# GpSimd's scatters of expert results, held at every second step until TensorE has finished the output sums of the step three later

**Trace summary.** How to read it: one execution, slowest core, us unless ns; L and a number is a source line. 1 busy time by engine, 2 the same in 40 slices (tenths; PEclk the granted TensorE clock), 3 DMA queues, 4 the chain that set the end, 5 groups by cost and what they waited for, 6 DMA issues and landing times. The chain is left out here.

```text
span 1367.3 us, 30667 instructions
## 1 busy us (share of the span) xinstructions
PE 1136.7 (83%) x8007; PEld 1036.6 (76%) x8008; DVE 1017.2 (74%) x2357; ACT 800.9 (59%) x1489; POOL 823.8 (60%) x902
## 2 busy tenths in 40 slices
PE   7699999999999999999999742999999999990000
PEld 6588898888888878988888641999999999990000
DVE  3789878988988888889888577566666666650999
ACT  3468556756765685667566561777777777770000
POOL 1523667766866686677666666577777777772000
PEclk9799999999999999999999975899999999995555
DMA  6001112221212122121211548566666666539998
GB/s 219 0 16 32 57 50 83 71 78 43 89 62 74 50 74 74 47 85 63 84 53 66 225 165 239 174 203 207 204 198 203 202 204 194 169 111 317 412 413 332
DMA packets 119841, 192.82 MB, mean 141 GB/s; under 512 B 17378, under 2 KB 93420, under 8 KB 118384
## 3 DMA queue, kind: packets, MB, share of 16 engines
q1 hardware_dynamic: 82672, 114.03, 25.9%
q0 software_dynamic: 26112, 67.68, 13.6%
q10 hardware_dynamic: 11008, 10.52, 2.3%
HBM read 101.09 MB, written 95.26 MB: 144 GB/s over the span
## 5 line engine op out<-in xcount | busy, mean ns | idle before, releaser
L1503 POOL DMA_INDIRECT expert_rows<-y,dest x288 | 286.8, 996 | 105.5 <-issue 84.0
L1405 PE MATMUL ps<-xt_hi,keys 128*128 128x128 f32 x1152 | 224.4, 281 | 0.0
L1405 PEld LDWEIGHTS ps<-xt_hi,keys 128*128 128x128 f32 x1152 | 189.2, 195 | 0.0
L1478 DVE TENSOR_TENSOR xt_lo<-ps,xt_hi 128x512 fp32r<-128x512 f32 x144 | 99.6, 692 | 109.3 <-ACT xt_hi L1434 107.1
L1218 POOL DMA_INDIRECT lists<-rows_even,slot x128 | 150.2, 1173 | 36.1 <-issue 34.9
L1218 POOL DMA_INDIRECT lists<-rows_odd,slot x128 | 144.6, 1129 | 38.5 <-issue 36.3
L1405 PE MATMUL ps<-xt_lo,keys 128*128 128x128 f32 x576 | 159.8, 277 | 0.0
L611 PE MATMUL ps<-wv_hi,k_hi 128*128 128x256 f32 x512 | 147.5, 288 | 1.9 <-DVE k_lo L919 1.9
L613 PE MATMUL ps<-wv_lo,k_hi 128*128 128x256 f32 x512 | 144.8, 283 | 0.0
L615 PE MATMUL ps<-wv_hi,k_lo 128*128 128x256 f32 x512 | 144.7, 283 | 0.0
L1559 DVE SCALAR_TENSOR_TENSOR resid<-ye,gates,resid 128x256 f32 (+1 forms) x256 | 101.7, 477 | 33.8 <-DMA ye<-expert_rows 33.3
(11 more groups left out here) (216 smaller groups left out, 3491.9 us busy)
## 6 DMA issues: line engine op xcount, KB each, us to landing
xr<-lists SPq DMA_DIRECT2D x288, 130.0 KB
ye<-expert_rows SPq DMA_DIRECT2D x32, 1024.0 KB, 21.2
x_sb<-in_x SPq DMA_DIRECT2D x16, 512.0 KB, 3.8
residual<-xp SPq DMA_DIRECT2D x16, 512.0 KB, 4.6
experts_raw<-in_expert_in SPq DMA_DIRECT2D x8, 1024.0 KB, 16.6
resid<-residual SPq DMA_DIRECT2D x4, 2048.0 KB, 16.3
out_dram<-resid ACTq DMA_DIRECT2D x32, 256.0 KB, 8.5
expert_rows<-y,dest POOLq DMA_INDIRECT x288
```

Source lines behind the costliest of these rows:

```text
L1405: mm = pe.matmul(ps[:, H + q % HBANKS, c], keys[:, q, s, half, k * DE:(k + 1) * DE], m[:, q, k, c], start=n == 0, stop=n == 3 * KD - 1)
L1478: dve.tensor_tensor(xt_lo[:, q].rearrange("p k b -> p (k b)"), ps[:, XT + q, :], xt_hi[:, q].rearrange("p k b -> p (k b)").bitcast(F32), A ...
L1503: pool.indirect_dma_start(expert_rows, bass.IndirectOffsetOnAxis(ap=dest[:, r, s:s + 1], axis=0), y[:, r, s, :], None, bounds_check=OUT_RO ...
```

**Timings so far.**

| | before |
|---|---|
| time, median of 3 runs | 1373.15 us (1372.38 to 1373.18) |
| time of the profiled execution | 1369.26 us |
| its span in the profile | 1367.3 us |
| mean granted TensorE clock | 0.919 of full speed |
| TensorE matmul busy | 1136.7 us (83%) |
| VectorE busy | 1017.2 us (74%) |
| GpSimd busy | 823.8 us (60%) |
| ScalarE busy | 800.9 us (59%) |

**Task.**

```python
sel_val, sel_idx = jax.lax.top_k(sigmoid(xt @ expert_sel.T), 4)
gate_full = zeros_like(gates).at[arange(N)[:, None], sel_idx].set(sel_val)
scores = relu(einsum('nd,edf->nef', xt, keys)) * gate_full[:, :, None]
out = einsum('nef,efv->nv', scores, values)
return x + out
```

**Modification.** At each step with an even number, GpSimd waits, beside the copy of this step's sums and the destinations, until TensorE's counter of finished output sums (`y_done`) stands at the step's number plus four, which is the end of the sums of the step three later. The last steps wait for the counter's end, 144. GpSimd's loop is now written out, with the last ring of 8 steps outside of the hardware loop.

```diff
+    HELD_STEPS, HOLD = 2, 4
...
     def on_gpsimd(pool):
         def step(i, r, ring):
             settled_on(pool, ycopy_ready, i + 1, dest_ready)
+            if r % HELD_STEPS == 0:
+                ahead = i + HOLD
+                settled_on(pool, y_done, min(ahead, NSTEPS) if isinstance(ahead, int) else ahead)
             for s in range(SUB):
                 pool.indirect_dma_start(
                     expert_rows, bass.IndirectOffsetOnAxis(ap=dest[:, r, s:s + 1], axis=0), y[:, r, s, :],
                     None, bounds_check=OUT_ROWS - 1, oob_is_err=False).then_inc(sent[r], 16)
 
-        loop(pool, step)
+        for i in range(RING):
+            step(i, i, 0)
+        with pool.Fori(1, NSTEPS // RING - 1) as ring:
+            for r in range(RING):
+                step(RING * ring + r, r, ring)
+        for i in range(NSTEPS - RING, NSTEPS):
+            step(i, i % RING, i // RING)
         pool.wait_ge(last_scattered, 16 * J * TOPK)
```

**Effect.** Change in run time: +0.48%.

The changed kernel takes 1379.09 us (1377.51 to 1380.22, 10 runs) against 1372.38 us (1368.55 to 1374.23, 10 runs): a ratio of 1.0048, 95% interval 1.0038 to 1.0058, so 6.7 us slower.

The account below looks back on a forecast made before the run. The prediction took TensorE and GpSimd to run almost without a gap in the expert part, which ends when the last scatters land. About half of a 6.7 us later end, 3.4 us, gave 1376.5 us, between 1370 and 1385.

Parts of the forecast that it names:

- "slower" as the likeliest outcome: For the whole kernel's time, chances of 0.48 for slower, 0.30 for the same and 0.22 for faster.
- TensorE's steps should stay as they are: Expert part: steps stay about 2.6 us, as VectorE's wait for scatters eight steps back keeps some microseconds in hand.
- The end of the expert part: Last scatters, held for later sums, end at 1246.3 against 1239.6, 6.7 us later; about half counts, 3.4 us.
- later scatters meet emptier queues: End of expert part: the residual's loads share the DMA engines with the last scatters, so part of 6.7 us comes free.
- The bound by GpSimd's own pace: Expert part: GpSimd has nearly no slack; from 870.3, 288 scatters at 1.29 us end at 1241.8 at best.

**Why the forecast's time was right and its reason wrong.**

**The time.** The prediction said 1376.5 us, 3.4 us more than before, between 1370 and 1385, with "slower" as the likeliest outcome. The kernel takes 1379.09 us, 6.7 us more (ratio 1.0048, 95% interval 1.0038 to 1.0058). The direction and the range held. The sum behind it did not: it put the whole loss at the end of the expert part and none in TensorE's steps. In the profiles the end shows 0.9 us, and the experiments lay about half of the loss on a wait inside the steps. That a loss which was not forecast filled the place of one that hardly came is luck.

**The step that failed: TensorE's steps should stay as they are, since VectorE keeps some microseconds in hand.** This was said, not worked out, though the trace of before has every number. VectorE writes the destinations of a step when the scatters of the step eight earlier have landed. Before, it wrote them 7.0 us (median) after the second of those scatters had started, and where it waits, a scatter is seen to land about 2.6 us after its start. So 4.4 us were in hand. The hold moves GpSimd from 1.6 to 8.1 us behind the copies, 6.5 us: 2.1 us too many. The changed trace shows just that: the destinations start 2.3 us after the start of the copy four steps earlier instead of 0.2 us. The Trainium skill, "DMA: Bandwidth & Descriptors", section "Anatomy of one DMA — SWDGE (gpsimd) path", gives about 2.0 us plus the bytes at 436 GB/s for a DMA from GpSimd, most of the 2.0 us for the confirmation that the last byte has landed. An estimate by that page for 128 rows of 1 KB is 2.3 us; the 2.6 us of this trace are near it. GpSimd's row in the trace shows only 0.99 us of a scatter, and as the Trainium skill, "Perfetto Trace Analysis", section "DMA Instruction — SWDGE (GPSIMD)", says, such a row ends when the descriptors are made and not when the data has moved; the 2.6 us agree.

**The main cause: VectorE's wait for landed scatters.** It is 0 before and 113.7 us in the changed kernel, and by the experiments it accounts for 3.2 to 3.6 us of the 6.7 us, about half. It first eats a reserve: before, VectorE waited 104.9 us for the high parts of the rows, which ScalarE writes, afterwards 4.3 us. With the reserve gone, VectorE's outputs come last for TensorE. Its 143 steps take 377.5 us instead of 370.5 in the profiles, but that alone shows little: with 16 places for destinations and no hold, one execution took 378.5 us for them with no such wait, while that kernel's runs are as fast as before (0.9998). The ratios of three runs show the cost. With the hold kept and the ring of destinations 16 steps deep, that wait is gone and the ratio falls from 1.0048 to 1.0022 (1.0002 to 1.0041). With no hold, but VectorE made to wait as long (107.4 us), the kernel gets slower by 0.0023 (0.0004 to 0.0041), 3.2 us. With the hold a step shorter (until the sums of the step two later are done), the wait is 57.0 us, 41.4 us of the reserve are left, and the time is that of before (0.9992, 0.9973 to 1.0010). So the wait costs from where the reserve ends on. Added alone it costs 3.2 us; its removal gives back 3.6 us by these ratios (0.0026 of 1372.38), and 5.5 us by the changed kernel's second ratio, 1.0062 (1.0041 to 1.0084), which was measured beside the kernel with the wait alone. As the intervals say, these sizes are good to some 2.5 us for the first, 3 us for the second and 4 us for the third. That the wait costs something is shown twice, each time with an interval that leaves out zero, if not by much.

How a late scatter reaches TensorE can be followed in one place. The changed kernel's timeline:

```profile
1156.36 0.98 POOL L1507 DMA_INDIRECT expert_rows<-y,dest  x1 [2.07 <-ACT y L1447]
...
1159.34 0.16 DVE L1493 TENSOR_REDUCE dest<-mark 128x2 uint32<-128x8 f32 x1 [2.60 <-DMA expert_rows<-y,dest]
...
1160.77 0.41 DVE L1487 SCALAR_TENSOR_TENSOR h_lo<-ps,h_hi 128x256 fp32r<-128x256 f32 x1
...
1161.29 0.19 PEld L1406 LDWEIGHTS ps<-xt_hi,keys 128*128 128x128 f32 x1 [1.01 <-issue]
...
1163.09 0.19 PEld L1420 LDWEIGHTS ps<-experts_w,h_hi 128*128 128x128 f32 x1 [0.38 <-issue]
```

GpSimd's scatter is 1.8 us late (3.06 us after the one before it, where 1.29 us is the rule); VectorE waits 2.60 us for it; its low parts of `h` end at 1161.18, and the keys' products, which wait for them among others, begin at 1161.29 after 1.01 us of nothing (the profile names no releaser for that gap; that it is the low parts follows from the kernel's own wait and the times); then TensorE stands idle for 0.38 us more. That step takes 3.90 us instead of 2.5 to 2.6. In the kernel with the hold and 16 destinations the same scatter is late by 1.7 us as well, but VectorE does not wait, and the same step of TensorE takes 2.52 us.

**The end of the expert part: the term that was mis-sized.** The prediction let the last scatter start 6.7 us later and counted half of it, 3.4 us. The 6.7 us rest on a row read one step off: the copy at 1230.87 us is that of step 142, and the sums of step 141, for which step 138 waits, were done at about 1229.0. ScalarE's last copies before, of steps 141 and 143:

```profile
1229.07 0.60 ACT L1446 ACTIVATE y<-ps 128x512 f32<-128x512 f32 x1 [0.57 <-PE ps L1421]
...
1232.75 0.60 ACT L1446 ACTIVATE y<-ps 128x512 f32<-128x512 f32 x1 [1.28 <-PE ps L1421]
```

With that the sum gives 4.9 us, and half of it 2.4. The last scatter starts 5.8 us later against TensorE's end (11.7 us instead of 5.9), but the first sum of the third part starts only 0.9 us later (30.4 us instead of 29.5). With the hold in the last eight steps only, this end is there alone, last scatter 11.8 us and first sum 30.5 us behind, and the time is that of before (0.9994, 0.9977 to 1.0011). The reason given was wrong too. It was that later scatters meet emptier queues; but the first load comes 13.6 us after the last scatter in the kernel before, in the changed one and with the hold at the end alone. What gives the time back is the load: before, 9.98 us pass from its issue to the first sum, while the residual's 8 MB still fill the DMA engines (348 GB/s, up to about 1259 us of the span), and in the changed kernel, where the residual is all but through, 5.12 us.

**The bound by GpSimd's own pace.** The prediction said that 288 scatters at 1.29 us cannot win back a late start. That held: from the first scatter at 872.68 us of the changed profile's span they would end at 1244.2 at best, and they ended at 1254.0. But little of the time hangs on it, as the end of the part shows.

**What stays open.** The changed kernel's 6.7 us are not shared out to the last one. The wait accounts for 3.2 to 3.6 us by the medians of the ratios and the end for 0.9 us by the profiles. With the hold and 16 places, where VectorE waits for no scatter, 0.0022 remain, 3.0 us (0.3 to 5.6), so the late scatters cost something beside that wait too. The end of that profile shows 1.9 us of it; yet with the hold in the last eight steps alone a late end cost nothing that can be measured, nor did scatters 6.5 us behind the copies with the hold a step shorter. And a wait of nearly the same length cost less without the hold: on the same chip, the kernel with the wait alone (107.4 us) lost 3.2 us, the changed one (113.2 us) 8.5 us. Whether the rest is the wait again, because with the hold a delay of TensorE also delays the scatters that VectorE waits for, or something else in the late scatters, was not tried.

The clock each run was granted is on record and sharpens this. Among the 35 runs of the kernel before on one chip, which spread over 11 us, a mean granted clock lower by 0.001 goes with a time longer by about 1.0 us. An estimate at equal clock, by one such line for each chip, gives 2.1 us (give or take 1.2) for the wait alone, 2.5 us (1.3) for the hold with 16 places, and 8.1 us (1.4) for the changed kernel beside the wait alone; the hold in the last eight steps, the hold a step shorter and the 16 places without a hold come out at -0.7, -0.1 and 0.0 us (1.3 each). So the wait and the late scatters both cost something by themselves, and the two costs added, though from two chips, do not make up the whole.

**What to carry to other kernels.**

A signal that is made later must be followed to all who wait for it, also those a ring further round: subtract the new lag and the landing time, not just the time that the profile shows for the issuing instruction, from the time at which the place is wanted again. An engine's idle time in front of its inputs is its reserve; as long as a new wait only replaced it here, nothing was lost that could be measured, and beyond it the other engines paid. A delay at the end of a part counts only as far as it outlasts the other work that the next part waits for.

**What the runs showed of the hardware.**

TensorE's granted clock rose from 0.50 to 1.00, from its lower level of 1.2 to 2.4 GHz, at very different times at the expert part's start: at 853 us in the kernel with the hold in the last eight steps only, at 863 us in the kernel before, at 873 us in that with 16 destinations and no hold. No matmul ran in any of them from 835 to 845 us, TensorE's first matmul after that came at 849.5, 848.0 and 853.3 us in the same order, and none of the waits in which the kernels differ can act before the first scatter. The first 16 steps took 40.9 to 45.1 us, which alone is more than half of the change's 6.7 us; a single profile of each kernel can't size such a change.

GpSimd halts now and then: for instance, the second scatter of step 106 started 3.06 us after the one before it in both profiles of the changed kernel, 2.97 us with 16 destinations and the hold, and 1.97 us in the kernel before, where 1.29 us is the rule. Why is not known.
